# Moving loads, one shifted copy and two transforms to other queues and engines in a two-layer convolution kernel

**Profiler page.** One profiled execution on the slowest core, in us unless ns is written; L12 is line 12 of the kernel. 1 busy time (PEld: TensorE's weight loads), 2 busy tenths in 40 slices (PEclk: granted clock), 3 DMA queues, 4 the chain that ended last, 5 costly groups with the idle time before them and its releaser, 6 DMA issues.

```text
span 3535.5 us, 100423 instructions
## 1 busy us (share of the span) xinstructions
PE 2824.3 (80%) x40520; PEld 1775.0 (50%) x40520; DVE 2897.7 (82%) x5744; ACT 2132.8 (60%) x2593; POOL 1652.0 (47%) x648
## 2 busy tenths in 40 slices
PE   3767767743338999898898999889889989899897
PEld 3766666642213545545454554545455454545545
DVE  7999999945459788988889798887979888888875
ACT  5888888858726555555455555545555554555544
POOL 4777777730044444444444444434444443444533
PEclk9777677775569999999999999999999999999998
DMA  6666666636571728355372826436282644628154
GB/s 197 203 201 203 197 199 200 208 62 129 119 128 29 161 51 186 71 129 119 81 168 44 187 66 134 112 89 151 61 187 52 148 109 92 137 63 192 42 128 97
DMA packets 491724, 453.34 MB, mean 128 GB/s; under 512 B 45141, under 2 KB 488917, under 8 KB 491222
## 3 DMA queue, kind: packets, MB, share of 16 engines
q1 hardware_dynamic: 491222, 446.36, 52.8%
HBM read 294.73 MB, written 142.61 MB: 124 GB/s over the span
## 4 chain that ended last, share of the span: by engine, by line
issue 30%; POOL 23%; PE 8%; DVE 7%; ACT 1%; DMA 1%; SPq 0%; POOLq 0%; ACTq 0%; DVEq 0%
POOL im_win L873 23%; PE ps L1156 5%; DVE im_mid L1000 3%; DVE im_x L985 1%; DVE im_bs L992 1%; PE ps L1137 1%; PE ps L1129 1%; PE ps L1121 1%; DMA im_x<-in_x_dram 1%; PE ps L1172 0%; DVE im_gi L971 0%; ACT im_win L917 0%; DVE im_xe L985 0%; POOLq L872 0%; ACT im_hn L914 0%
## 5 line engine op out<-in xcount | busy, mean ns | idle before, releaser
L873 POOL TENSOR_TENSOR im_win<-im_hn,im_win 128x1024 f16<-128x1024 f32 (+1 forms) x512 | 1101.6, 2154 | 1405.5 <-ACT im_win L917 1396.9
L1156 PE MATMUL ps<-im_mid,im_lw 128*32 128x512 f16 x9792 | 1092.6, 382 | 175.1 <-DVE im_mid L1000 140.3
L1000 DVE COPY im_mid<-im_win 64x2080 f16<-64x2080 f16 (+2 forms) x1152 | 935.9, 822 | 195.9 <-POOL im_win L873 187.8
L1156 PE MATMUL ps<-im_win,im_lw 128*32 128x512 f16 x9216 | 1085.3, 396 | 0.0
L1156 PEld LDWEIGHTS ps<-im_mid,im_lw 128*32 128x32 f16 x9792 | 667.5, 99 | 585.6 <-DVE im_mid L1000 170.4
L258 POOL TENSOR_TENSOR sp_lo<-sp_xt,sp_hi 128x2048 f16<-128x2048 f32 x128 | 522.1, 4079 | 225.6 <-DVE sp_hi L411 187.6
L917 ACT CAST im_win<-im_hn 128x1024 f16<-128x1024 f32 (+1 forms) x512 | 536.9, 1049 | 16.2
L908 ACT ACTIVATE im_hn<-im_x,im_scc 128x1024 f32<-128x1024 f32 x192 | 238.7, 1243 | 500.3 <-PE ps L1137 360.1
L985 DVE SCALAR_TENSOR_TENSOR im_x<-ps,im_q,im_x 128x1024 f32<-128x1024 f32 x384 | 492.7, 1283 | 54.7 <-PE ps L1156 43.5
L1156 PEld LDWEIGHTS ps<-im_win,im_lw 128*32 128x32 f16 x9216 | 467.2, 100 | 3.3
L1137 PE MATMUL ps<-im_win,im_lw 128*64 128x512 f16 x1536 | 436.8, 393 | 9.1 <-DVE im_mid L1000 9.1
(11 more groups left out here) (128 smaller groups left out, 3663.5 us busy)
## 6 DMA issues: line engine op xcount, KB each, us to landing
sp_xt<-in_x_dram SPq DMA_DIRECT2D x128, 1024.0 KB, 5.9
im_x<-in_x_dram SPq DMA_DIRECT2D x384, 256.0 KB, 5.2
out_dram<-im_x SPq DMA_DIRECT2D x384, 256.0 KB, 4.5
im_xe<-in_x_dram SPq DMA_DIRECT2D x128, 256.0 KB, 5.3
out_dram<-im_xe SPq DMA_DIRECT2D x128, 256.0 KB, 3.9
modes<-sp_xi SPq DMA_DIRECT2D x256, 32.0 KB, 4.2
modes_scratch<-mx_g SPq DMA_DIRECT2D x16, 512.0 KB, 8.4
im_gm<-modes_scratch SPq DMA_DIRECT2D x32, 256.0 KB, 6.4
```

The source lines that it names most:

```text
L873: nc.gpsimd.tensor_tensor(win[a][:, 1, g0:g0 + GC, X0:X0 + W + 1 - a], hn[h][:, :, 0:W + 1 - a], win[a][:, 0, g0:g0 + GC, X0:X0 + W + 1 - ...
L1000: last = nc.vector.tensor_copy(to, of)
L1156: last = nc.tensor.matmul(ps[32 * j:32 * j + 32, bank, W * at:W * (at + count)], lw1[:, wl, j, dx, :], rhs, start=(dx == wl == xl == at == 0),
```

**Timings so far.**

| what | value |
|---|---|
| time, median of 3 | 3538.06 us |
| profiled execution, its own time | 3537.35 us |
| its span | 3535.5 us |
| TensorE matmuls busy (PE) | 2824.3 us, 80% |
| VectorE busy (DVE) | 2897.7 us, 82% |
| ScalarE busy (ACT) | 2132.8 us, 60% |
| GpSimd busy (POOL) | 1652.0 us, 47% |
| one image of the repeating part (from 2071.14 to 2222.71 us) | 151.57 us |
| median landing of a store of `im_x`, 256 KB | 4.5 us |
| landing of the one 32.5 KB transfer `im_mid<-im_win` of an image | 2.0 us |
| TensorE step `p` of the first layer (2011.00 to 2012.96 us) | 1.96 us |
| one matmul of the inverse transform (L1172), 128 in one image | 379 ns |

**Task.**

```python
# layer 0: group norm, then 1x1 convolution over (x, d/dh x, d/dw x) plus a Fourier layer
h = _gn(x)                                    # 16 groups of 2 channels
feats = concatenate([h, dh(h), dw(h)], axis=1)
diff = einsum('bchw,oc->bohw', feats, conv_w) + conv_b
top = einsum('bixy,ioxy->boxy', rfft2(h)[:, :, :32, :32], w1)
bot = einsum('bixy,ioxy->boxy', rfft2(h)[:, :, -32:, :32], w2)
x = x + diff + irfft2(top and bot, zero elsewhere)
# layer 1: group norm, then 3x3 convolution with padding 1
x = x + conv3x3(_gn(x), weight) + bias
```

**Patch.** Loads are issued from ScalarE's instruction stream, on its own queue, instead of SyncE's, at fixed chunks of `produce`; each of the eight chunk pairs has its own load and store semaphore. In the first layer, VectorE's copy of partitions 0 to 63 into `mid` is replaced by a transfer of partitions 0 to 31 on the sync queue (`shift`; the first layer's weights for the other 32 are zero). Two of the four inverse transforms are done between the statistics and the second layer, with `INV` and `INV_HI` giving where TensorE and ScalarE do their parts. The next image's chunks 4 to 6 are produced after the second layer, not inside it.

```diff
@@ -65,7 +65,8 @@
 NP = 3
 IP = 4
 EC = 4
-INV = (2, 5, 8, 11)
+INV = (-1, -1, 4, 9)
+INV_HI = (1, 2, 7, 12)
 
 
 
@@ -705,8 +706,7 @@
         ps = ctx.enter_context(nc.psum_tensor("ps", [P, 2 * NP, 512], F32))
         ps_s = ctx.enter_context(nc.psum_tensor("ps_s3", [P, 512], F32))
 
-        x_in = [sem(f"x1_in{i}") for i in range(2)]
-        xe_in = [sem(f"xe_in{i}") for i in range(2)]
+        x_in = [sem(f"x1_in{i}") for i in range(NC // 2)]
         gm_in = sem("gm_in")
 
 
@@ -721,7 +721,7 @@
         def start_load(sp, b, par, m):
             for r in range(J):
                 sp.dma_start(place(par, 2 * m, 2, slice(32 * r, 32 * r + 32)), rows(x, b, m)[r]
-                             ).then_inc(xe_in[m] if m < 2 else x_in[m % 2], 16)
+                             ).then_inc(x_in[m], 16)
 
         def load_modes(sp, b):
             for r in range(2):
@@ -739,6 +739,7 @@
         h_out = [sem("hn_out0"), sem("hn_out1")]
         hi_out = sem("win_hi")
         lo_out = sem("win_lo")
+        mid_in = [sem(f"mid_in{i}") for i in range(RING)]
         below0 = sem("below0")
         skewed = [sem("skewed0"), sem("skewed1")]
         edged = sem("edged1")
@@ -747,7 +748,7 @@
         inv_ps = sem("inv_ps")
         inv_hi = sem("inv_hi")
         bn_out = sem("bn_out")
-        o_st = [sem(f"o_st{i}") for i in range(2)]
+        o_st = [sem(f"o_st{i}") for i in range(NC // 2)]
         gm_dc = sem("gm_dc")
         own = sem("own3")
         mean_in = sem("mean_in")
@@ -756,6 +757,7 @@
         std_out = sem("std3_out")
         norm_out = sem("norm3_out")
         stepped = sem("stepped")
+        stepped_a = sem("stepped_a")
         block = ctx.enter_context(nc.Block())
 
 
@@ -782,19 +784,16 @@
         def made(a, b, k):
 
             if a == 1:
-                c = 16 + k if is_(b, B - 1) else 20 + k + max(0, k - 12)
-            elif k >= EC + RING - 1 or is_(b, 0):
-                c = k
+                c = 16 + k if is_(b, B - 1) else 20 + k
             else:
-                c = k - 16 if k < EC else 2 * k - 7
+                c = k - 16 if k < EC and not is_(b, 0) else k
             return 32 * b + c, c % 2
 
         def skews(a, k):
 
             slot = k % RING
             g0 = GC * slot
-            i = 1 if a == k == 0 else 0
-            r = [(mid[a][0:64, :, g0 + i:g0 + GC, :], win[a][0:64, :, g0 + i:g0 + GC, :])]
+            r = [(mid[a][0:64, :, g0:g0 + GC, :], win[a][0:64, :, g0:g0 + GC, :])] if a else []
             if slot < RING - 1:
                 r.append((mid[a][64:128, :, g0 + 1:g0 + GC + 1, :], win[a][64:128, :, g0:g0 + GC, :]))
             else:
@@ -817,52 +816,52 @@
 
                 sp.sem_inc(stepped, 1)
 
-            def load(b, par, m):
-
-                if m < 2:
-                    wait(sp, xe_in[m], 64 * b)
-                    step_over()
-                    wait(sp, o_st[m], 64 * (4 * (b - 2) + 1))
-                else:
-                    wait(sp, x_in[m % 2], 64 * (3 * b + (m - 2) // 2))
-                    step_over()
-                    wait(sp, o_st[m % 2], 64 * (4 * (b - 1) + m // 2 + 1))
-                start_load(sp, b, par, m)
-
             def store(b, par, m):
                 sp.wait_ge(freed, unit(1, b, 2 * m + 1)[0] + 1)
                 step_over()
                 for r in range(J):
                     sp.dma_start(rows(out, b, m)[r], place(par, 2 * m, 2, slice(32 * r, 32 * r + 32))
-                                 ).then_inc(o_st[m % 2], 16)
+                                 ).then_inc(o_st[m], 16)
+
+            def shift(b, k):
+
+                wait(sp, conv[0], 2 * NC * b + 2 * (k - RING + 1))
+                step_over()
+                sp.wait_ge(lo_out, made(0, b, k)[0] + 1)
+                g0 = GC * (k % RING)
+                sp.dma_start(mid[0][0:32, :, g0 + (k == 0):g0 + GC, :], win[0][0:32, :, g0 + (k == 0):g0 + GC, :]
+                             ).then_inc(mid_in[k % RING], 16)
 
             def body(b, par, more, inverts):
 
-                load(b, par, NC // 2 - 1)
-                if inverts:
-                    sp.wait_ge(inv_ps, IP * (b + 2))
-                    load_modes(sp, b + 2)
-                sp.wait_ge(skewed[0], NC * b + NC)
+                for k in range(7, NC):
+                    shift(b, k)
+                    if inverts and k == 10:
+                        sp.wait_ge(inv_ps, IP * (b + 2))
+                        load_modes(sp, b + 2)
+                sp.wait_ge(conv[0], 2 * NC * b + 2 * (NC - RING) + 1)
 
                 sp.dma_start(mid[0][0:32, :, 0:1, :], win[0][96:128, :, GR - 1:GR, :]).then_inc(below0, 16)
+                if more:
+                    for k in range(EC):
+                        shift(b + 1, k)
                 for m in range(NC // 2):
                     store(b, par, m)
-                    if inverts and m in (1, 2):
-                        load(b + 2, par, m - 1)
-                    if more and m > 2:
-                        load(b + 1, 1 - par, m - 1)
-
-            load(0, 0, 2)
-            load(0, 0, 3)
+                    if more and m == NC // 2 - 2:
+                        shift(b + 1, 4)
+                if more:
+                    for k in (5, 6):
+                        shift(b + 1, k)
+
+            shift(0, 0)
+            shift(0, 1)
             sp.wait_ge(inv_ps, IP)
             load_modes(sp, 1)
-            for m in range(4, 7):
-                load(0, 0, m)
-            for m in range(2):
-                load(1, 1, m)
+            for k in range(2, 7):
+                shift(0, k)
             turns(sp, body)
-            for i in range(2):
-                sp.wait_ge(o_st[i], 64 * 4 * B)
+            for i in range(NC // 2):
+                sp.wait_ge(o_st[i], 64 * B)
 
         @block.gpsimd
         def _(pool):
@@ -882,8 +881,9 @@
                         low(0, b + 1, k)
                 for k in range(NC):
                     low(1, b, k)
-                    if more and 12 <= k < 15:
-                        low(0, b + 1, k - 8)
+                if more:
+                    for k in range(EC, EC + RING - 1):
+                        low(0, b + 1, k)
 
             for k in range(EC + RING - 1):
                 low(0, 0, k)
@@ -891,6 +891,17 @@
 
         @block.scalar
         def _(act):
+            def step_over():
+
+                act.sem_inc(stepped_a, 1)
+
+            def load(b, par, m):
+
+                wait(act, x_in[m], 64 * b)
+                step_over()
+                wait(act, o_st[m], 64 * (b - 1 if m < 2 else b))
+                start_load(act, b, par, m)
+
             def produce(a, b, k, par):
 
                 n, h = made(a, b, k)
@@ -900,10 +911,7 @@
                 wd = W + 1 - a
                 src = place(par, k)
                 if a == 0:
-                    if k < EC:
-                        act.wait_ge(xe_in[k // 2], 64 * (b + 1))
-                    else:
-                        act.wait_ge(x_in[k // 2 % 2], 64 * (3 * b + (k // 2 - 2) // 2 + 1))
+                    act.wait_ge(x_in[k // 2], 64 * (b + 1))
                     s, t = scc[par][:, 0:1], scc[par][:, 1:2]
                     nc.scalar.activation(hn[h][:, :, 0:W], src, ACT.Identity, bias=t, scale=s).then_inc(h_out[0], 1)
 
@@ -934,6 +942,10 @@
             def body(b, par, more, inverts):
                 for k in range(EC + RING - 1, NC):
                     produce(0, b, k, par)
+                    if k in (7, 9):
+                        load(b, par, 6 + (k == 9))
+                    if more and k in (12, 14):
+                        load(b + 1, 1 - par, (k - 12) // 2)
                 if more:
                     scales(b + 1, 1 - par)
                     for k in range(EC):
@@ -943,11 +955,16 @@
                 act.wait_ge(norm_out, b + 1)
                 for k in range(NC):
                     produce(1, b, k, par)
-                    if inverts and k - 3 in INV:
-                        invert(b + 2, INV.index(k - 3), par)
-                    if more and 12 <= k < 15:
-                        produce(0, b + 1, k - 8, 1 - par)
-
+                    if more and k in (11, 12, 14, 15):
+                        load(b + 1, 1 - par, 2 + (11, 12, 14, 15).index(k))
+                    if inverts and k in INV_HI:
+                        invert(b + 2, INV_HI.index(k), par)
+                if more:
+                    for k in range(EC, EC + RING - 1):
+                        produce(0, b + 1, k, 1 - par)
+
+            for m in range(2, 4):
+                load(0, 0, m)
             scales(0, 0)
             for i in range(IP):
                 invert(0, i, 0)
@@ -955,6 +972,8 @@
                 produce(0, 0, k, 0)
             for i in range(IP):
                 invert(1, i, 1)
+            for m in range(4, 6):
+                load(0, 0, m)
             for k in range(EC, EC + RING - 1):
                 produce(0, 0, k, 0)
             turns(act, body)
@@ -1057,6 +1076,8 @@
```

(12 more changed lines are left out.)

**Estimate beforehand.** TensorE was taken to set the 151.6 us image, with VectorE as full in the first layer. Gains less new waits came to 8 us over about 14 images, near 110 us: 3430 us, 8 in 10 between 3360 and 3535.

**Outcome.** Change in run time: +2.8%.

The changed kernel took 3632.26 us (median of 4 runs, 3620.39 to 3650.68) against 3535.26 us for the kernel before (4 runs): a ratio of 1.0276, 95% interval 1.0224 to 1.0328. It is slower.

The account below looks back on a forecast made before the run.

Parts of the forecast that it names:

- The transfers of chunks 5 and 6 go out behind the last store: 2 us of new wait.: Sync queue, end of an image: the next image's two transfers issued after the last store add 2 us of wait.
- small transfers behind 1 MB stores: Strongest way to slower: with ScalarE stalling on stores, 10 us of gaps an image against 8 saved, 3566 us; slower 0.14.
- 5 us an image: Before and in the second layer: statistics follow the last step sooner, two inverse transforms fill the wait; 5 us gained.
- remove most: End of second layer: loads on ScalarE's queue, next image's three chunks after the layer; 5 us with the unnamed waits.
- sometimes waits for a store to land: ScalarE: counted against the gain beside 23 us an image spent issuing loads; no size given for these waits.
- does not shorten: First layer: taking out one VectorE copy, half of 1.39 us, leaves TensorE's even steps as long, since they do not wait.

**Why the prediction was wrong.**

The forecast was 3430 us, faster, by 8 us an image; the kernel took 3632.26 us, slower by 6 us an image.

**The main cause.** The new transfers of the next image's chunks 5 and 6 were issued behind the image's last store on the sync queue. SyncE waited for that store's data to be ready and took 3.06 us to issue it, and then the transfer's packets moved only when nearly all of the store's 1 MB had. In one image chunk 5's input was there at 2198.87 us, its transfer was issued at 2204.84 and landed at 2211.03, and TensorE, which needed it at 2204, stood 7.18 us. As a mean over the images the tenth of a first layer's 32 steps took 8.42 us instead of 1.97. With those two transfers put ahead of the last store, and nothing else changed, the kernel took 3541.22 us: 91 of the 97 us lost.

**"The transfers of chunks 5 and 6 go out behind the last store: 2 us of new wait."** The mechanism was right, the size was not: 7.6 us an image in the first layer. I had added the store's issue, and left out how late a transfer lands in that place: 6.29 us after its issue, where it took 2.43 when issued ahead of the store (medians). How much of that is the store's data ahead of it and how much the loads beside it stays open: with all three placements mended, as below, the transfer stood ahead of the store, had 0.64 to 1.04 MB of loads beside it and took 6.35 us. The prediction did name small transfers behind 1 MB stores as its strongest way to slower; with 10 us of gaps an image it made that 3566 us, still below what was measured, since most of the 8 us of gains was missing too.

**"5 us an image" from the statistics following sooner and the transforms filling the wait.** This step failed. The transforms did fill the wait (the stage that holds it went from 6.99 to 5.91 us with two transforms of 1.73 us in it, where about 3 us each had been estimated), but the second layer's sixth step then took 6.99 us, where a plain one takes 1.96: two times 2.46 us of VectorE's halves and two times 2 us of ScalarE's stood ahead of the second layer's next copies. I had counted only TensorE's part of a transform. With the transforms put back inside the second layer, on top of the right order of transfers, the kernel went from 3541.22 to 3479.02 us: moving them cost 62 us. The wait for the statistics itself hardly fell (20.4 us over 8 images to 16.0 over 7, so 2.6 to 2.3 each).

**Loads on ScalarE's queue "remove most" of the wait at the end of the second layer, 5 us.** This step failed too. The wait kept its size, 6.4 us at steps 25 and 26 before and after (worked out from their lengths against a plain step of 1.96 and 1.73 for a transform), and changed its cause: ScalarE now stands for the store of the place to land before it issues the load, in one image 5.4 us and then 2.69 us to issue. The prediction had "sometimes waits for a store to land" and gave it no price. With each of the second layer's four loads one place later, on top of the right order, that wait was 0.1 us, though steps 28 and 30 grew to 2.49 and 3.65 us, and the kernel took 3478.70 us: the early places cost 62 us.

**Taking out one copy "does not shorten" the first layer's even steps.** Right: they took 1.97 us before and after. What the prediction missed is that the relief was needed in the new order: with VectorE's copies put back in place of the transfers and all else as changed, the kernel took 3627.23 us. TensorE then waited for VectorE in the first layer, where the same 1152 copies took VectorE longer than before (1056.2 against 935.9 us in the whole kernel). Why they did is argued, not tested.

**The balance.** With the order, the transforms and the loads all three mended, the kernel took 3412.66 us, 0.965 of before. Adding back 91, 62 and 62 us gives 3628 us, 4 us from the 3632.26 measured. What was left of the change was thus worth over 120 us, and three placements gave it back. An image of the mended kernel is 9.84 us shorter than before (155.23 to 145.39), where 8 had been forecast, but the gain is not where the prediction put it. Of it, 7.04 us lie in the second layer's steps 17 to 32, whose long wait at step 26 is gone, 2.32 ahead of that layer's first step, and none in the first layer or the statistics (49.67 to 49.77 and 16.18 to 16.17 us). How the 7.04 divide between the loads' queue, chunks 4 to 6 coming after the layer and the copies taken out, no run shows.

**What to carry to other kernels.**

A small transfer that an engine will soon wait for must not stand behind a bulk store on the same queue: count when the issuing engine gets to it, the store's bytes ahead of it and the loads beside it, not the transfer's own 2 us. A load that reuses a stored place, issued from an engine that computes, stops that engine until the store has landed; put it a place later, where the store is long down. When work is moved into a gap of one engine, price its halves on the other engines too, above all where they restart and nothing is buffered.

**What the runs showed of the hardware that was not expected.**

VectorE's copies stood while GpSimd ran. In the changed kernel a 64-partition copy took 0.70 us in one place and 2.47 in another:

```profile
2203.51 0.70 DVE L1019 COPY im_mid<-im_win 64x2080 f16<-64x2080 f16 x1
2178.76 2.47 DVE L1019 COPY im_mid<-im_win 64x2080 f16<-64x2080 f16 x1
```

Both met a subtraction of GpSimd's. The first began 0.04 us ahead of one, the second in the middle of one that ran from 2178.18 to 2180.67 us:

```profile
2203.55 2.58 POOL L872 TENSOR_TENSOR im_win<-im_hn,im_win 128x1028 f16<-128x1028 f32 x1 [2.01 <-ACT im_win L925]
2178.18 2.49 POOL L872 TENSOR_TENSOR im_win<-im_hn,im_win 128x1024 f16<-128x1024 f32 x1 [0.16 <-ACT im_win L925]
```

The slow copy ended 0.56 us after GpSimd did. That is the rule in this trace: of its 640 copies of 2080 elements, 249 began while a subtraction ran, took 1.79 us on average, and all but 3 of them ended 0.55 to 0.57 us after it; the other 391 took 0.63 to 0.70 us. A subtraction that began while such a copy ran took 2.49 us, the others 2.08 (medians). So the one that began first ran, and the other stood until it was done. The Trainium skill, page "SBUF — State Buffer", section "SBUF: two separate sides", says that the two engines share a pair of ports as an exclusive lock, which whichever starts first holds for its whole instruction; on VectorE's side it names the two-port modes and operations with two inputs from SBUF. The trace agrees, with those 0.70 and 2.47 us; that the copies run in a two-port mode no row shows. It is why 256 copies fewer freed VectorE of only 33.6 us: 249 of 640 met a running subtraction, 175 of 880 before.

TensorE's clock fell while it stood those 7.18 us. The granted clock was 1.00 (2.4 GHz) in the stretch 2186 to 2200 us, 0.50 (1.2 GHz) in 2211 to 2216 and 1.00 again in 2216 to 2222, and a 512-column matmul took 0.61 to 0.64 us at the lower level instead of 0.38 to 0.40. The eleventh step's 3.33 us, against 1.97 for a plain one, are that: the wait cost about 1.4 us more than its own length.
